# The last store of each projection stage in two token halves, on one core of Trainium2

## The chip, the cores and the metric

The kernel runs on 1 core of one Trainium2 chip. The metric is the device time of one execution in microseconds (us). A core has five engines, each with its own instruction stream: TensorE (PE in the rows; PEld is its weight load), VectorE (DVE), ScalarE (ACT), GpSimd (POOL) and SyncE (SP), which issues every transfer of this kernel. The transfers run on 16 DMA engines. Engines wait for each other with semaphores.

## The reference

A tensor x of 256 x 256 positions with 128 channels in float32 goes through one attention layer along its rows (layer norm, four heads, residual) and then through two triangle multiplications, outgoing and incoming. Each of the two does this:

```python
zn = _layer_norm(z, ln_in_w, ln_in_b)
a = sigmoid(zn @ w_ag + b_ag) * (zn @ w_ap + b_ap)
b = sigmoid(zn @ w_bg + b_bg) * (zn @ w_bp + b_bp)
if outgoing:
    p = einsum('bijc,bkjc->bikc', a, b)
else:
    p = einsum('bjic,bjkc->bikc', a, b)
p = _layer_norm(p, ln_out_w, ln_out_b) @ w_z + b_z
z = z + p * sigmoid(zn @ w_g + b_g)
```

## The kernel before

The program has five stages, with a barrier of all engines between them: attention, then for each triangle multiplication a projection stage (`triangle_projections`, names with `po_` for outgoing and `pi_` for incoming) and a product stage (`triangle_product`, `to_` and `ti_`). A projection stage computes a and b for all tokens and writes them to the HBM tensor `ab`. The product stage loads a and b from there (`load_ab`, lines 895 to 898).

A projection stage works on 128 groups of four tiles of 128 tokens. VectorE's `gated` (line 646) makes the last product of a tile and writes it into one of two buffers `ab_out`, which hold 64 tiles each, that is 16 groups. Each product adds 1 to `ab_set` (which starts at `AB_AHEAD` = 4). SP stores a full buffer with `store(m)`, m from 0 to 7: it waits until 16 more groups are done and issues two DMAs, one for each half of the 128 blocks of channels (line 590). `ab` is laid out as [token half, partition, row half, channel block n, column i, channel pair c]. A store writes, for each partition and each block n, 64 columns x 2 channels x 4 bytes = 512 contiguous bytes, at a pitch of 1 KB. A DMA thus moves 128 partitions x 64 blocks = 8192 runs, 4 MB. VectorE asks on `ab_stored` before it starts to fill a buffer again.

SP's stream is in order: `load(n)` brings in x for eight groups in two DMAs, and after every second load a store is issued. All loads are issued by the time that store 6 is. What stands at the end of the stage is

```python
store(STORES - 1)
for buf in range(2):
    sp.wait_ge(ab_stored[buf], STORES // 2 * 2 * 16 + STORED_AHEAD)
```

with the barrier behind it. The loops over groups run two buffers (32 groups) at a time; the last 32 groups are written out. Some passes of the next groups are done ahead of a group (statistics five groups ahead, normalisation three, transposition one), so the last groups of a stage have less work around them.

Of the kernel before, what the change touches and what calls it, by code (L numbers as in the profile page):

```python
# [465 lines left out]
def triangle_projections(nc, outgoing, x, ab, tokens, ln_w, ln_b, w_parts, b_parts):  # L466
# [7 lines left out]
    JT = T // P  # L474
    HALVES, NCB, CB = ab.shape[2], ab.shape[3], ab.shape[5]
    GI, XI, SI = 4, 32, 64
    G = L * JT // GI
    GS, GX = SI // GI, XI // GI
    STORES, LOADS = G // GS, G // GX
# [3 lines left out]
    ab_v = ab.rearrange("t p h n (s i) c -> t h s p n (i c)", i=SI)  # L483
    tokens_v = tokens[:].rearrange("p v t l -> p v (t l)")

    with ExitStack() as ctx:
        tag = "po_" if outgoing else "pi_"

        def sb(name, shape, dt=F32):
            return ctx.enter_context(nc.sbuf_tensor(tag + name, shape, dt))  # L490
# [4 lines left out]
        def sem(name):  # L495
            return ctx.enter_context(nc.semaphore(tag + name))
# [6 lines left out]
        w_raw, w_gain, bias, w_part, w = (sb(n, [P, NW]) for n in ("w_raw", "w_gain", "bias", "w_part", "w"))  # L503
        w_hi, w_lo = sb("w_hi", [P, NW], F32R), sb("w_lo", [P, NW], F32R)
        x_in = [sb(f"x_in{i}", [P, XI, D]) for i in range(2)]
        ab_out = [sb(f"ab_out{i}", [P, NCB, SI, CB]) for i in range(2)]
# [12 lines left out]
        x_loaded, ab_stored = ([sem(f"{n}{i}") for i in range(2)] for n in ("x_loaded", "ab_stored"))  # L519
        stats_set, mean_set, eps_set, rstd_set, scaled_set, shift_set, xn_set, zT_done, hi_set, lo_set, ab_done, sig_set, ab_set, tokens_set = (sem(n) for n in (  # L520
            "stats_set", "mean_set", "eps_set", "rstd_set", "scaled_set", "shift_set", "xn_set", "zT_done", "hi_set", "lo_set", "ab_done", "sig_set", "ab_set", "tokens_set"))
# [50 lines left out]
        AB_AHEAD, STORED_AHEAD = GI, 1  # L572

        with nc.Block() as block:

            @block.sync
            def _(sp):
                PER_T = L // XI

                def load(n):  # L580
                    for half in (slice(0, XI // 2), slice(XI // 2, XI)):
                        sp.dma_start(x_in[n % 2][:, half, :], x_v[n // PER_T, n % PER_T, :, half]).then_inc(x_loaded[n % 2], 16)

                def store(m):
                    sp.wait_ge(ab_set, (m + 1) * (GS * GI) + AB_AHEAD)
                    t, at = m // (STORES // JT), m % (STORES // JT)
                    per_half = STORES // JT // HALVES
                    middle = NCB // 2
                    for part in (slice(0, middle), slice(middle, NCB)):
                        sp.dma_start(ab_v[t, at // per_half, at % per_half, :, part],  # L590
                                     ab_out[m % 2][:, part, :, :].rearrange("p n i c -> p n (i c)")).then_inc(ab_stored[m % 2], 16)

                load(0)
                sp.dma_start(g_col[:], ln_w.rearrange("(c a) -> c a", a=1)).then_inc(w_loaded, 16)
                sp.dma_start(b_col[:], ln_b.rearrange("(c a) -> c a", a=1)).then_inc(w_loaded, 16)
                for i in range(4):
                    sp.dma_start(w_raw[:, i * D:(i + 1) * D], w_parts[i]).then_inc(w_loaded, 16)
                    sp.dma_start(bias[:, i * D:(i + 1) * D], b_parts[i].rearrange("(a c) -> a c", a=1).to_broadcast([P, D])).then_inc(w_loaded, 16)
                load(1)
                for n in range(2, LOADS):  # L600
                    sp.wait_ge(xn_set, (n - 1) * GX)
                    load(n)
                    if n % 2 == 1:
                        store(n // 2 - 1)
                store(STORES - 1)
                for buf in range(2):
                    sp.wait_ge(ab_stored[buf], STORES // 2 * 2 * 16 + STORED_AHEAD)

            @block.gpsimd
            def _(pool):  # L610
# [609 lines left out]
```

## Time and profile before

| | us |
|---|---|
| median of 3 runs | 4263.28 (4261.51 to 4267.07) |
| the profiled execution's own time | 4265.54 |
| its span, first to last instruction | 4263.7 |
| first projection stage, first load to last store's issue | 1920.3 to 2384.6 |
| second projection stage, first load to last store's issue | 3094.9 to 3553.4 |

The profile is of one execution. Its times count from the start of the span. The medians and the profiled execution differ by 2.3 us, so a step's cost is worked out within the profile and then taken from the median.

### The profile page before, as it was taken

The page shows a single profiled execution, that of the slowest core. Times are in us where ns is not written, and L with a number is a line of the kernel's source. Part 1 is how long each engine was busy: PE and PEld are TensorE (multiplying, and loading weights), DVE is VectorE, ACT ScalarE, POOL GpSimd, SP SyncE. Part 2 cuts the span into 40 slices and gives each one's busy share as a digit, 9 for nine tenths or more (in the row PEclk, how much of TensorE's full clock was granted, in tenths as well). Part 3 has the DMA queues.
Part 4 walks back from the last instruction along what each step waited for, and adds up shares of the span by engine and source line. Part 5 has one row for each costly group of instructions (what it writes and reads, how often), then busy time and mean ns, then how long its engine had stood idle before and what let it go on. Part 6 is the DMA issues. An engine that isn't in the chain of part 4 may idle for free. (4 is left out here: it accounts for less than half of the span.)

```text
span 4263.7 us, 121930 instructions
## 1 busy us (share of the span) xinstructions
PE 3876.6 (91%) x35360; PEld 3333.7 (78%) x35360; DVE 2948.7 (69%) x10981; ACT 3097.5 (73%) x6214; POOL 1879.1 (44%) x3120
## 2 busy tenths in 40 slices
PE   7999999999999999987999589999879995899998
PEld 5777777777777777776777479999767784799997
DVE  4666666666666666657998327777879993377778
ACT  5777777777777777767999447777879993577777
POOL 4444444444444444434444115555644441155556
PEclk9999999999999999998999799999989997999999
DMA  4666666666666666655787799998447777999984
GB/s 120 161 160 164 160 163 161 160 165 159 163 162 160 165 160 162 163 133 145 225 233 222 237 352 343 332 333 285 139 146 222 227 241 241 349 344 331 333 279 138
DMA packets 728658, 910.16 MB, mean 213 GB/s; under 512 B 49056, under 2 KB 413088, under 8 KB 724384
## 3 DMA queue, kind: packets, MB, share of 16 engines
q1 hardware_dynamic: 728480, 908.26, 70.9%
q8 instruction: 53, 0.87, 0.1%
q14 instruction: 125, 1.02, 0.1%
HBM read 471.87 MB, written 234.88 MB: 166 GB/s over the span
## 5 line engine op out<-in xcount | busy, mean ns | idle before, releaser
L252 DVE TENSOR_REDUCE at_row_max<-at_bank_s 128x2 f32<-128x512 f32 x1024 | 704.2, 688 | 522.2 <-PE at_bank_s L369 522.1
L318 ACT ACTIVATE at_pT<-at_bank_sT 128x512 f32<-128x512 f32 x1024 | 594.1, 611 | 89.3 <-PE at_bank_sT L381 89.2
L337 ACT ACTIVATE at_packed<-at_bank_T 32x1024 fp32r<-32x1024 f32 x256 | 260.4, 1017 | 436.3 <-PE at_bank_T L449 436.3
L381 PE MATMUL at_bank_sT<-at_packed 128*128 128x256 f32 x2048 | 446.7, 303 | 88.1 <-ACT at_pT L318 86.4
L369 PE MATMUL at_bank_s<-at_packed 96*128 96x256 f32 x2048 | 503.4, 328 | 1.3 <-DMA at_packed<-at_parts 1.0
L226 POOL TENSOR_TENSOR at_var_eps<-at_mean_var,at_eps 128x2 f32<-128x2 f32 x256 | 49.9, 195 | 969.1 <-DVE at_mean_var L299 969.1
L381 PEld LDWEIGHTS at_bank_sT<-at_packed 128*128 128x128 f32 x2048 | 312.9, 190 | 143.8 <-issue 107.8
L220 POOL TENSOR_SCALAR at_xn<-at_x_in,at_mean_var,at_rstd 128x128 f32<-128x128 f32 x512 | 402.7, 795 | 0.6
L369 PEld LDWEIGHTS at_bank_s<-at_packed 96*128 96x128 f32 x2048 | 333.7, 192 | 15.9 <-DMA at_packed<-at_parts 1.3
L719 ACT ACTIVATE po_xn<-po_x_in,po_rstd_shift 128x128 f32<-128x128 f32 x512 | 295.6, 589 | 23.0 <-POOL po_rstd_shift L633 23.0
L719 ACT ACTIVATE pi_xn<-pi_x_in,pi_rstd_shift 128x128 f32<-128x128 f32 x512 | 297.0, 592 | 20.4 <-POOL pi_rstd_shift L633 20.4
L1075 ACT ACTIVATE to_p_acc<-to_bank_p 128x512 f32 (+1 forms) x128 | 136.6, 1067 | 205.6 <-PE to_bank_p L1141 205.6
L1075 ACT ACTIVATE ti_p_acc<-ti_bank_p 128x512 f32 (+1 forms) x128 | 136.6, 1067 | 205.3 <-PE ti_bank_p L1141 205.3
L1141 PE MATMUL to_bank_p<-to_b_in,to_a_in 128*128 128x128 f32 x2048 | 268.7, 284 | 16.5 <-DMA to_b_in<-ab 15.6
L1141 PE MATMUL ti_bank_p<-ti_b_in,ti_a_in 128*128 128x128 f32 x2048 | 268.8, 284 | 16.4 <-DMA ti_b_in<-ab 15.5
L1141 PEld LDWEIGHTS to_bank_p<-to_b_in,to_a_in 128*128 128x128 f32 x2048 | 253.9, 199 | 24.1 <-issue 17.5
L1141 PEld LDWEIGHTS ti_bank_p<-ti_b_in,ti_a_in 128*128 128x128 f32 x2048 | 253.7, 199 | 24.2 <-issue 19.1
L971 POOL TENSOR_TENSOR ti_y<-ti_gate,ti_x_in 128x512 f32<-128x512 f32 x128 | 163.4, 1276 | 244.9 <-DVE ti_gate L1058 243.7
L971 POOL TENSOR_TENSOR to_y<-to_gate,to_x_in 128x512 f32<-128x512 f32 x128 | 163.4, 1277 | 244.2 <-DVE to_gate L1058 244.2
L398 PE MATMUL at_bank_kq<-at_zT,at_w 128*128 128x256 f32 x1024 | 267.7, 383 | 1.2 <-DVE at_parts L273 0.7
L389 PE MATMUL at_bank_o<-at_pT,at_v 128*32 128x256 f32 x4096 | 268.0, 379 | 0.0
L389 PE MATMUL at_bank_o<-at_pT,at_ones 128*32 128x256 f32 x4096 | 267.9, 379 | 0.0
(206 smaller groups left out, 11311.9 us busy)
## 6 DMA issues: line engine op xcount, KB each, us to landing
at_packed<-at_parts SPq DMA_DIRECT2D x1024, 192.0 KB, 3.3
ab<-po_ab_out SPq DMA_DIRECT2D x16, 4096.0 KB, 23.5
to_a_in<-ab SPq DMA_DIRECT2D x128, 512.0 KB, 5.1
to_b_in<-ab SPq DMA_DIRECT2D x128, 512.0 KB, 6.7
ab<-pi_ab_out SPq DMA_DIRECT2D x16, 4096.0 KB, 23.5
ti_a_in<-ab SPq DMA_DIRECT2D x128, 512.0 KB, 5.0
ti_b_in<-ab SPq DMA_DIRECT2D x128, 512.0 KB, 6.9
at_x_in<-in_x SPq DMA_DIRECT2D x256, 128.0 KB, 2.9
```

Of the source, the lines that this page charges most:

```text
L220: last = nc.gpsimd.tensor_scalar(xn[b][:, t, :], x_in[s.buf(3, 4)][:, t, :], mean_var[b][:, t, 0:1], rstd[b][:, t:t + 1], ALU.subtract, AL ...
L252: nc.vector.tensor_reduce(row_max[s.buf(0)][:, :, h], bank_s[h % 2][:].rearrange("p (t k) -> p t k", t=QT), AX_X, ALU.max).then_inc(row_ma ...
L318: nc.scalar.activation(pT[s.buf(-1)][pair][:, t, :, :].rearrange("p h q -> p (h q)"), bank_sT[t][:], ACT.Exp, scale=SCALE).then_inc(p_set, 1)
L337: nc.scalar.activation(packed[s.buf(0, 4)][MAX_ROWS, :, QUERIES, :], bank_T[MAX_ROWS, T:2 * T].rearrange("p (a t) -> p a t", a=1).to_broad ...
L369: last = nc.tensor.matmul(bank_s[h % 2][:, t * T:(t + 1) * T], packed[b][0:PARTS, h, QUERIES, t * P:(t + 1) * P], packed[b][0:PARTS, h, KE ...
L381: last = nc.tensor.matmul(bank_sT[t][:, i * T:(i + 1) * T], packed[b][:, h, KEYS, t * P:(t + 1) * P], packed[b][:, h, QUERIES, :], start=T ...
L389: last = nc.tensor.matmul(bank_o[HD * h:HD * (h + 1), cols], stationary(t, h), pT[s.buf(-2)][h // 2][:, t, h % 2, :], start=(t == 0), stop ...
L398: last = nc.tensor.matmul(bank_kq[:, i * T:(i + 1) * T], w[:, cols], zT[s.buf(2)][:], start=True, stop=True)
L719: done = nc.scalar.activation(xn[b][:, tile, :], x_in[s.x_buf(3)][:, s.x_pos(3) * GI + tile, :], ACT.Identity, bias=rstd_shift[b][:, 1, ti ...
L971: nc.gpsimd.tensor_tensor(y[b][:], gate[b][:], x_in[j][:], ALU.add).then_inc(y_set, 1)
L1075: nc.scalar.activation(p_acc[quarter % 2][:, :, cols].rearrange("p k c -> p c k"), bank_p[j % 2][:].rearrange("p (c k) -> p c k", c=4), AC ...
L1141: last = nc.tensor.matmul(bank_p[j % 2][:, c * P:(c + 1) * P], a_in[j][:, t, pair, :, one], b_in[j][:, t, pair, :, one], start=(t == 0), s ...
```

## The change

The last store of each projection stage is no longer issued by `store(STORES - 1)` but by a function of its own. It goes in two parts: columns 0 to 31 of the buffer, for which SP waits until eight of the buffer's 16 groups are done, and columns 32 to 63, for which it waits for all 16. Each part is two DMAs, as before one for each half of the channel blocks. A run in HBM is now 32 x 2 x 4 = 256 bytes; the number of runs of a DMA is still 8192, and a DMA moves 2 MB. `ab_stored[1]` counts four DMAs for this store in place of two, and the final wait asks for 32 more on it.

```diff
+                def store_last_by_halves():
+                    m = STORES - 1
+                    t, at = m // (STORES // JT), m % (STORES // JT)
+                    per_half = STORES // JT // HALVES
+                    middle = NCB // 2
+                    to = ab_v[t, at // per_half, at % per_half].rearrange("p n (w k) -> p n w k", w=2)
+                    for w in range(2):
+                        sp.wait_ge(ab_set, m * (GS * GI) + (w + 1) * (GS * GI // 2) + AB_AHEAD)
+                        for part in (slice(0, middle), slice(middle, NCB)):
+                            sp.dma_start(to[:, part, w], ab_out[m % 2][:, part, w * (SI // 2):(w + 1) * (SI // 2), :].rearrange("p n i c -> p n (i c)")).then_inc(ab_stored[m % 2], 16)
...
-                store(STORES - 1)
-                for buf in range(2):
-                    sp.wait_ge(ab_stored[buf], STORES // 2 * 2 * 16 + STORED_AHEAD)
+                store_last_by_halves()
+                sp.wait_ge(ab_stored[0], STORES // 2 * 2 * 16 + STORED_AHEAD)
+                sp.wait_ge(ab_stored[1], (STORES // 2 + 1) * 2 * 16 + STORED_AHEAD)
```

SP's stream at the end of the first projection stage, before (a row is the line, the transfer's destination and source, and the shape; `po_ab_out0` and `po_ab_out1` are the two buffers):

```order
L590 DMA ab<-po_ab_out1 128x64x128 x2
L582 DMA po_x_in0<-x_at 128x16x128 x2
L582 DMA po_x_in1<-x_at 128x16x128 x2
L590 DMA ab<-po_ab_out0 128x64x128 x2
L590 DMA ab<-po_ab_out1 128x64x128 x2
L574 UNCONDITIONAL_BRANCH
```

The same place of the same engine now (new code has moved the later lines down by 11):

```order
L590 DMA ab<-po_ab_out1 128x64x128 x2
L582 DMA po_x_in0<-x_at 128x16x128 x2
L582 DMA po_x_in1<-x_at 128x16x128 x2
L590 DMA ab<-po_ab_out0 128x64x128 x2
L602 DMA ab<-po_ab_out1 128x64x64 x4
L574 UNCONDITIONAL_BRANCH
```

The last two DMAs of 64 columns have become four of 32, with a wait ahead of the first and of the third; what stands ahead of them and behind them is as before.

SP's stream at the end of the second projection stage and the start of the product stage behind it, before:

```order
L582 DMA pi_x_in1<-x_mid 128x2048 x2
L590 DMA ab<-pi_ab_out0 128x64x128 x2
L590 DMA ab<-pi_ab_out1 128x64x128 x2
L574 UNCONDITIONAL_BRANCH
L893 UNCONDITIONAL_BRANCH
L897 DMA ti_a_in0<-ab 128x2x512
L898 DMA ti_b_in0<-ab 128x2x512
```

And now:

```order
L582 DMA pi_x_in1<-x_mid 128x2048 x2
L590 DMA ab<-pi_ab_out0 128x64x128 x2
L602 DMA ab<-pi_ab_out1 128x64x64 x4
L574 UNCONDITIONAL_BRANCH
L904 UNCONDITIONAL_BRANCH
L908 DMA ti_a_in0<-ab 128x2x512
L909 DMA ti_b_in0<-ab 128x2x512
```

Here too only the last store is split; the loads of the product stage still stand behind the final wait and the barrier. The instructions of the other engines are the same, in the same order.

## Rows read from the trace of the kernel before

**Rows 1.** The page: busy time of each engine, its share of the span, instructions.
```profile
PE 3876.6 (91%) x35360; PEld 3333.7 (78%) x35360; DVE 2948.7 (69%) x10981; ACT 3097.5 (73%) x6214; POOL 1879.1 (44%) x3120
```
**Rows 2.** Timeline, end of the first projection stage: start, duration, instruction, [idle before].
```profile
2384.11 0.43 DVE L646 TENSOR_TENSOR po_ab_out<-po_bank_ab,po_sig 128x256 f32<-128x256 f32 x1 [0.27 <-ACT po_sig L728]
2384.56 12.96 SPq L590 DMA_DIRECT2D ab<-po_ab_out  x2
2415.79 0.38 SPq L897 DMA_DIRECT2D to_a_in<-ab  x1
...
2416.97 1.97 PE L1125 MATMUL to_bank_g<-to_ident,tokens 128*128 128x128 f32 x8 [33.31 <-POOL to_ident L951]
```
**Rows 3.** SP's waits, 2325 to 2420 us: us in total, times, longest.
```profile
SPq L607 <- DMA ab<-po_ab_out: 17.5, 1, 17.5
```
**Rows 4.** Line 590 from 2380 to 2420 us: issue to landing of its two DMAs.
```profile
L590 SPq DMA_DIRECT2D ab<-po_ab_out x2: 372/6460/12549, 2384.6 to 2385.0; - x2
...
DMA to landing us min/median/max: 16.0/23.0/30.0
```
**Rows 5.** Timeline of SP, end of the second projection stage.
```profile
3553.41 13.13 SPq L590 DMA_DIRECT2D ab<-pi_ab_out  x2
3584.67 0.38 SPq L897 DMA_DIRECT2D ti_a_in<-ab  x1
```
**Rows 6.** SP's waits, 3490 to 3590 us.
```profile
SPq L607 <- DMA ab<-pi_ab_out: 17.3, 1, 17.3
```
**Rows 7.** Windows: length, busy PE, PEld, DVE, ACT, POOL; PEclk, DMA share, GB/s.
```profile
2386.00:2414.00 28.00, 0.00 (x0) 0.00 (x0) 0.00 (x0) 0.00 (x0) 0.00 (x0) 0.54 0.99 289
2413.00:2415.00 2.00, 0.00 (x0) 0.00 (x0) 0.00 (x0) 0.00 (x0) 0.00 (x0) 0.50 0.74 220
3582.00:3584.00 2.00, 0.00 (x0) 0.00 (x0) 0.00 (x0) 0.00 (x0) 0.00 (x0) 0.50 0.67 201
```
**Rows 8.** DMA from 2386 to 2414 us: packets; share of 16 engines' time.
```profile
DMA packets 15839, 8.10 MB, mean 289 GB/s; under 512 B 16, under 2 KB 15839, under 8 KB 15839
...
q1 hardware_dynamic: 15839, 8.10, 99.2%
```
**Rows 9.** DMA from 2500 to 2510 us, in the first product stage.
```profile
DMA packets 2007, 3.87 MB, mean 387 GB/s; under 512 B 117, under 2 KB 117, under 8 KB 2007
...
q1 hardware_dynamic: 2007, 3.87, 104.6%
```
**Rows 10.** Timeline of VectorE: gated products around group 119 of both stages.
```profile
2357.65 0.75 DVE L646 TENSOR_TENSOR po_ab_out<-po_bank_ab,po_sig 128x256 f32<-128x256 f32 x2
...
2359.17 0.39 DVE L646 TENSOR_TENSOR po_ab_out<-po_bank_ab,po_sig 128x256 f32<-128x256 f32 x1
...
2360.85 0.75 DVE L646 TENSOR_TENSOR po_ab_out<-po_bank_ab,po_sig 128x256 f32<-128x256 f32 x2
...
2364.05 0.74 DVE L646 TENSOR_TENSOR po_ab_out<-po_bank_ab,po_sig 128x256 f32<-128x256 f32 x2
...
2367.24 0.74 DVE L646 TENSOR_TENSOR po_ab_out<-po_bank_ab,po_sig 128x256 f32<-128x256 f32 x2
...
3528.05 0.39 DVE L646 TENSOR_TENSOR pi_ab_out<-pi_bank_ab,pi_sig 128x256 f32<-128x256 f32 x1
```
**Rows 11.** Timeline of SP: issue of store 6 in the first stage.
```profile
2334.00 12.99 SPq L590 DMA_DIRECT2D ab<-po_ab_out  x2
```
**Rows 12.** Windows around the end of store 6's data, both stages.
```profile
2363.00:2364.00 1.00, 1.00 (x6) 0.84 (x5) 1.00 (x4) 1.00 (x5) 0.92 (x2) 1.00 0.90 258
2364.00:2366.00 2.00, 2.00 (x13) 1.66 (x12) 1.93 (x11) 2.00 (x7) 0.49 (x3) 1.00 0.05 15
...
3532.00:3533.00 1.00, 1.00 (x6) 0.80 (x6) 1.00 (x5) 1.00 (x5) 0.90 (x2) 1.00 0.90 263
```
**Rows 13.** Windows after TensorE's restart in the first product stage.
```profile
2430.00:2436.00 6.00, 5.86 (x27) 5.86 (x28) 0.97 (x2) 1.05 (x1) 0.00 (x0) 0.50 0.59 203
2436.00:2440.00 4.00, 4.00 (x35) 4.00 (x34) 0.00 (x0) 2.15 (x2) 0.00 (x0) 0.97 0.93 323
```

## The prediction

> **What bounds the kernel now.** The change touches only the end of the two projection stages, so the page as a whole matters little: TensorE is busy for 91% of the span there [rows 1]. I read next the order of instructions at the end of the first projection stage [rows 2]. Look at the three rows in order: VectorE's last gated product starts at 2384.11 us and takes 0.43, so all of a and b is in SBUF at 2384.54. SP issues the last store at 2384.56. The next thing that SP does is the first load of the product stage, at 2415.79. TensorE stands idle for 33.3 us. Between these two SP rows lies one transfer and a wait for it: the two DMAs take 12.96 us of SP's time and SP then waits 17.5 us at line 607 [rows 3]. So the wait ends at 2384.56 + 12.96 + 17.5 = 2415.02, and the longer landing time, 30.0 us for the second DMA, issued 0.37 us after the first [rows 4], agrees: 2414.9. The exposed store is 30.46 us. The second projection stage has the same tail: 13.13 + 17.3 = 30.43 us, with the next load at 3584.67 [rows 5, 6]. Nothing computes in these 61 us of 4263; whoever shortens them shortens the kernel by as much.
>
> What limits the transfer in the tail is seen in the busy shares [rows 7]: all 16 DMA engines are busy (0.99) and move 289 GB/s. The data stream ends at about 2413 + 0.74 x 2 = 2414.5.
>
> **What a packet costs.** The change doesn't change the bytes; it halves the contiguous run in HBM from 64 x 2 x 4 = 512 B to 256 B and so doubles the packets per byte. So the price of one packet decides. In the pure store stretch [rows 8] 15839 packets of 512 B take 99.2% of 16 engines over 28 us: 0.992 x 16 x 28 / 15839 = 28.06 ns each. The whole last store is 2 x 8192 = 16384 packets, 1024 per engine, hence 1024 x 28.06 ns = 28.73 us of data, and 30.46 - 28.73 = 1.73 us of fixed time (issue to first data, last data to semaphore). The data then start at 2414.5 - 28.73 = 2385.8.
>
> The trace has no 256 B data packets. The nearest other size is the 2 KB packet of the product stage's loads [rows 9]: 1.046 x 16 x 10 us over 2007 packets is 83.4 ns. 117 of those 2007 are small; if they cost nothing, the 1890 others cost 88.6 ns. A straight line from 512 B to 2048 B has a slope of (83.4 - 28.06) / 1536 = 0.0360 or (88.6 - 28.06) / 1536 = 0.0394 ns per byte. Taken down by 256 B this gives 28.06 - 9.2 = 18.8 or 28.06 - 10.1 = 18.0 ns. I take the middle, **18.4 ns**, an estimate from these rows. The two bounds: a packet can't cost less than its share of bytes at the rate already seen for 512 B, 14.0 ns, unless small packets were cheaper per byte, which the 2 KB rows speak against; and, if bytes didn't count at all, it costs what a 512 B packet costs, 28.06 ns.
>
> The Trainium skill ("DMA: Bandwidth & Descriptors", section "Why small descriptors are slow") states a fixed overhead of about 3 cycles per packet beside one cycle for each 32 B; by it a 256 B packet costs (8 + 3) / (16 + 3) = 0.58 of a 512 B one, an estimate of 16.2 ns, and the sum would be 24.2 us in place of the 19.8 us below. The 512 B and 2 KB rows point to a somewhat larger fixed part, so the rows decide.
>
> **Step by step.**
>
> 1. *The first half is issued early.* Its wait asks for 7 x 64 + 32 = 480 columns, that is groups 0 to 119. Counted back from the last product, group 120's first product starts at 2360.85, and group 119's last one at 2359.17, taking 0.39 [rows 10]: released at 2359.56, 25 us before the second half. In the second stage it is 3528.05 + 0.39 = 3528.44.
>
> 2. *It doesn't start there.* Store 6, issued at 2334.00 [rows 11], still occupies every DMA engine: the share is 0.90 in the microsecond to 2364 and then 0.05 [rows 12]. So the first half's data begin at 2363.9 (second stage: 0.90 in the microsecond to 3533, so 3532.9). From there they take 1024 x 18.4 ns = 18.84 us: done at 2382.7, 3 us before the second half's data can begin (2385.8). In the second stage it ends at 3551.7 against 3554.6. The first half is hidden, narrowly. Were that cover gone, each microsecond of it would be paid in full.
>
> 3. *The tail.* The second half is again two DMAs with 1024 packets per engine: 18.84 + 1.73 = **20.57 us** in place of 30.46, so 9.9 us less in each stage.
>
> 4. *SP.* Two more DMAs are issued per stage. SP's time for a pair is 12.99 and 12.96 us [rows 2, 11] for 16384 descriptors; the new pairs have as many descriptors. The first pair occupies SP from 2359.6 to about 2372.6, with all 32 loads of the stage already issued ahead of it and nothing behind it but the second half's wait: no cost. Behind the second pair only the final wait stands, and 12.96 us of issue is less than 18.84 us of data, so issue doesn't become the limit either (at 14.0 ns per packet, 14.4 us, it would not yet).
>
> 5. *Compute beside the early half.* Six to seven more groups now run beside a busy DMA. Group 120's first products start 2360.85 - 2357.65 = 3.20 us after group 119's, with the DMA engines full; with them idle the next two groups are 2367.24 - 2364.05 = 3.19 us apart [rows 10]. Cost nothing; if each of seven groups lost 0.05 us, 0.4 us.
>
> 6. *VectorE's waits.* `ab_stored[1]` gets 32 more, but after the last wait of VectorE on it, so no buffer comes free earlier or later.
>
> 7. *The start of the product stage* shifts as a block. TensorE's granted clock falls to 0.5 (the 1.2 GHz level) after it stops (it averages 0.54 over 2386 to 2414 [rows 7], so all but some 2 us of that stretch are at the low level), and it is still 0.50 at 2430 to 2436 and 0.97 after that [rows 13]. An idle time some 10 us shorter is still over 20 us, far longer than the time the clock took to fall, so I count no gain from it: the low stretch before 2436 comes with the restart.
>
> Sum: 2 x 9.9 = 19.8 us. The profiled execution took 4265.54 us with a span of 4263.7; that becomes 4245.7. It stands 2.3 us above the median of the runs, 4263.28, which becomes **4243.5 us**, 0.46% less. A measurement of this kernel tells changes of over 0.2% (8.5 us) from none.
>
> **The rivals.** With c the cost of a 256 B packet, the cases are stretches of c.
>
> - *Below 21.3 ns* ((2385.8 - 2363.9) / 1024) the first half is hidden, and the tail is 1.73 + 1.024 c. At 14.0 ns the gain is 14.4 us per stage, 4234.5 us; at 18.4 it is my forecast.
> - *From 21.3 to 24.7 ns* the first half spills into the second's time. Both halves then form one queue from 2363.9 with 2048 packets per engine, and its end at 2363.9 + 2.048 c decides. At 23 ns it ends at 2411.0 in place of 2414.5: 3.5 us per stage, 4256.3 us, not to be told from no change. For it: a packet that must be written in part may cost more than the line says. Against it: the line is fitted on sizes on which it needs a fixed part of only some 8 to 10 ns.
> - *Slower, from 24.7 ns on* ((2414.5 - 2363.9) / 2048). If each 256 B packet costs as much as one of 512 B, the one queue ends at 2363.9 + 57.5 = 2421.4, 6.9 us later than now, and in the second stage at 3532.9 + 57.5 = 3590.4 in place of 3582 + 0.67 x 2 = 3583.3 [rows 7], 7.1 us later: **4277.3 us**. For it: no row shows a data packet under 512 B, and the stream holds 289 GB/s with all engines busy, as if packets set it. Against it: the 2 KB packets take three times a 512 B packet, so bytes count. At 56 ns, twice a 512 B packet, the queue would end 64 us later, 4392 us.
> - *No effect:* only if the store were hidden already; TensorE's 33.3 us of idle time rules that out.
>
> The third case is what the Trainium skill's page "DMA: Bandwidth & Descriptors", section "Specifications", speaks for: transfers need at least 512 B for line rate, and below that the DMA engine does a read-modify-write. No row here shows a data packet below that size, so its price stays open.
>
> **How the numbers follow.** Forecast case 0.64; spill without loss 0.14; slower case from 24.7 ns 0.22, of which 0.02 falls within 0.2%. Of the spill case 0.04 (c under 22.6 ns) is still faster by over 0.2%. So faster 0.68, same 0.12, slower 0.20. The range goes from 4234 (bytes alone) to 4266 (no gain, with the spread of the runs); what it leaves out is the slower case, 0.2. The forecast's own range is 4234 to 4252.
>
> **What would show it.** The profile after should have four DMAs of 2 MB per stage at line 602; the first pair issued at about 2359.6; a DMA share near 1 until about 2382.7 with a short gap before the last pair; a packet price of 18 ns in the tail (8192 x 2 packets in 18.8 us); SP's final wait ending 20.6 us after the last issue; the first loads of the two product stages at about 2406 and 3565; the product stages as long as before. The prediction is wrong if the packet price in the tail is over 21 ns, if no gap stands between the halves, or if groups slow down beside the early half.

## The result and the profile after

The changed kernel takes 4247.12 us (median of 6 runs, 4244.6 to 4249.56), the kernel before 4264.25 us (6 runs, 4261.51 to 4271.28): 17.1 us less, a ratio of 0.9958 with a 95% interval of 0.9945 to 0.9971, that is 12.4 to 23.5 us. The profiled execution has a span of 4245.1 us in place of 4263.7, 18.6 us less.

SP's timeline at the end of the first projection stage, beside [rows 2, 11]. New code moves the lines down by 11: 602 is the split store, 618 the final wait, 908 the product stage's first load.

```profile
2332.93 13.00 SPq L590 DMA_DIRECT2D ab<-po_ab_out  x2
2358.51 34.37 SPq L602 DMA_DIRECT2D ab<-po_ab_out  x4
2405.11 0.38 SPq L908 DMA_DIRECT2D to_a_in<-ab  x1
```

The merged row of four hides when the second pair goes. Asked for a later stretch, the same view starts with it; its second-stage twin follows, and then VectorE's last product of group 119:

```profile
2383.52 9.37 SPq L602 DMA_DIRECT2D ab<-po_ab_out  x2
...
3543.98 9.29 SPq L602 DMA_DIRECT2D ab<-pi_ab_out  x2
...
2358.09 0.39 DVE L657 TENSOR_TENSOR po_ab_out<-po_bank_ab,po_sig 128x256 f32<-128x256 f32 x1
```

SP's final waits in the two stages, beside [rows 3, 6]:

```profile
SPq L618 <- DMA ab<-po_ab_out: 11.4, 1, 11.4
...
SPq L618 <- DMA ab<-pi_ab_out: 11.8, 1, 11.8
```

So the tails are 9.37 + 11.4 = 20.77 us and 9.29 + 11.8 = 21.09 us, where they were 30.46 and 30.43. The windows show the early half under the computation and the late half behind it (columns as in [rows 7]):

```profile
2362.00:2363.00 1.00, 1.00 (x6) 0.84 (x5) 1.00 (x5) 1.00 (x5) 0.92 (x2) 1.00 1.01 278
2363.00:2364.00 1.00, 1.00 (x8) 0.78 (x7) 0.93 (x5) 1.00 (x5) 0.22 (x2) 1.00 0.91 227
...
2365.00:2381.00 16.00, 16.00 (x80) 13.26 (x79) 12.06 (x36) 13.98 (x38) 2.93 (x7) 1.00 0.89 218
...
2382.00:2383.00 1.00, 0.62 (x3) 0.18 (x1) 0.54 (x2) 0.69 (x2) 0.00 (x0) 1.00 0.35 84
2383.00:2384.00 1.00, 0.00 (x0) 0.00 (x0) 0.42 (x1) 0.04 (x1) 0.00 (x0) 1.00 0.00 0
...
2386.00:2402.00 16.00, 0.00 (x0) 0.00 (x0) 0.00 (x0) 0.00 (x0) 0.00 (x0) 0.53 0.88 217
...
2403.00:2404.00 1.00, 0.00 (x0) 0.00 (x0) 0.00 (x0) 0.00 (x0) 0.00 (x0) 0.50 0.69 173
```

Store 6 hands over to the early half near 2363, where GB/s falls from 278 to 227. The early half is done at about 2382.4, and the late half's data begin at about 2384.5; between them the DMA engines stand still, so nothing spills into the late half. In the second stage it is the same: the share is 0.01 and 0.04 in the two microseconds from 3543 to 3545. The price of a packet comes from the DMA view of the late stretch, beside [rows 8]:

```profile
DMA packets 13589, 3.47 MB, mean 217 GB/s; under 512 B 13589, under 2 KB 13589, under 8 KB 13589
...
q1 hardware_dynamic: 13589, 3.47, 88.2%
```

One 256 B packet per 16 x 16 us / 13589 = 18.84 ns and engine. The share adds up the packets' own times, 0.882 x 18.84 = 16.6 ns each, where it was 99.2% in the 512 B stream [rows 8]. Whether that leaves room on the engines isn't shown by the share alone: in runs below it reads 1.29 and 1.64, so packets' times can overlap.

Stage by stage (from the first load of a stage, and from the end of its final wait):

| | before, us | after, us | difference |
|---|---|---|---|
| attention, to the first load of the projection | 1920.32 | 1919.61 | -0.7 |
| first projection stage | 2415.02 - 1920.32 = 494.70 | 2404.29 - 1919.61 = 484.68 | -10.0 |
| first product stage | 3094.88 - 2415.02 = 679.86 | 3085.33 - 2404.29 = 681.04 | +1.2 |
| second projection stage | 3583.84 - 3094.88 = 488.96 | 3565.07 - 3085.33 = 479.74 | -9.2 |
| second product stage, to the end of the span | 679.86 | 680.03 | +0.2 |

### The profile page after: what moved, and what is told of

The parts are those of the page before. It is cut to its first block and busy times, and to the rows that moved or that the text cites. A ratio compares the mean times of both kernels' runs of the same rounds, so it can differ in the third digit from the quotient of the medians.

```text
span 4245.1 us, 121934 instructions
## 1 busy us (share of the span) xinstructions
PE 3876.7 (91%) x35360; PEld 3332.7 (79%) x35360; DVE 2945.8 (69%) x10981; ACT 3095.2 (73%) x6214; POOL 1878.8 (44%) x3120
## 5 line engine op out<-in xcount | busy, mean ns | idle before, releaser
L730 ACT ACTIVATE po_xn<-po_x_in,po_rstd_shift 128x128 f32<-128x128 f32 x512 | 282.5, 557 | 22.4 <-POOL po_rstd_shift L644 22.4
L730 ACT ACTIVATE pi_xn<-pi_x_in,pi_rstd_shift 128x128 f32<-128x128 f32 x512 | 283.2, 555 | 21.5 <-POOL pi_rstd_shift L644 21.5
L1152 PE MATMUL ti_bank_p<-ti_b_in,ti_a_in 128*128 128x128 f32 x2048 | 268.9, 284 | 16.2 <-DMA ti_b_in<-ab 15.3
L1152 PEld LDWEIGHTS to_bank_p<-to_b_in,to_a_in 128*128 128x128 f32 x2048 | 254.1, 199 | 24.5 <-issue 18.3
```

What stands on the lines that cost most here:

```text
L730: done = nc.scalar.activation(xn[b][:, tile, :], x_in[s.x_buf(3)][:, s.x_pos(3) * GI + tile, :], ACT.Identity, bias=rstd_shift[b][:, 1, ti ...
L1152: last = nc.tensor.matmul(bank_p[j % 2][:, c * P:(c + 1) * P], a_in[j][:, t, pair, :, one], b_in[j][:, t, pair, :, one], start=(t == 0), s ...
```

## The experiments

The theory: the gain is one tail of packets less in each stage, hidden under the last eight groups, and what is left is 1024 packets per engine at 18.84 ns. The rivals: the smaller DMAs are quicker in themselves; the one queue doesn't feed the engines; the price follows bytes, a floor, or the place of a run within 256 B.

### Both halves at the end

The edit takes the early issue away and keeps the small packets.

```diff
-                        sp.wait_ge(ab_set, m * (GS * GI) + (w + 1) * (GS * GI // 2) + AB_AHEAD)
+                        sp.wait_ge(ab_set, (m + 1) * (GS * GI) + AB_AHEAD)
```

> The last store goes in two token halves, but both wait for the last group; nothing is issued early. Theory (the gain comes from hiding the first half; a 256 B packet costs 18.9 ns, from the 217 GB/s of the tail after the change): the tail is one queue of 2048 packets per engine, 38.6 us, plus 1.7 us of fixed time, 40.3 in place of 30.5 us before, so 9.9 us more in each stage, +19.7 us, about 4284 us. Rival (two DMAs of 2 MB are in themselves quicker than one of 4 MB, early issue adds little): no slower than before, 4264 us or less.

Measured: 4288.22 us against 4269.94 of the kernel before on the same chip, ratio 1.0046 (1.0032 to 1.0060). Its timeline, wait and DMA rows:

```profile
2390.32 28.73 SPq L602 DMA_DIRECT2D ab<-po_ab_out  x4
...
SPq L618 <- DMA ab<-po_ab_out: 11.4, 1, 11.4
...
DMA packets 28871, 7.38 MB, mean 217 GB/s; under 512 B 28871, under 2 KB 28871, under 8 KB 28871
```

The tail is 28.73 + 11.4 = 40.13 us (40.3 expected), and 16 x 34 / 28871 = 18.84 ns per packet over 34 us (2393 to 2427). Splitting alone costs 9.7 us per stage; issuing the first half early turns that into a gain of 9.7. The rival has fallen.

### The late half from two queues

ScalarE issues the second DMA of the last pair.

```diff
-                        for part in (slice(0, middle), slice(middle, NCB)):
+                        for part in (slice(0, middle), slice(middle, NCB))[:2 - w]:
...
+                act.wait_ge(ab_set, (m + 1) * (GS * GI) + AB_AHEAD)
+                act.dma_start(to[:, NCB // 2:, 1], ab_out[m % 2][:, NCB // 2:, SI // 2:, :].rearrange("p n i c -> p n (i c)")).then_inc(ab_stored[m % 2], 16)
```

> As the changed kernel, but ScalarE issues the second of the last two DMAs, so the last half comes from two queues at once. In the tail after the change the DMA share is only 0.88 while packets come at 18.9 ns. Theory A (one queue doesn't feed the engines fast enough; the engine itself needs 0.88 x 18.9 = 16.6 ns): the share goes to 1, the last half takes 17.0 us of data in place of 19.3, the tail is about 18.5 us in place of 20.8, and the time is some 4.5 us under the changed kernel, about 4243 us. Theory B (the gap belongs to the 256 B packet, in the engine or in memory): share 0.88 and 217 GB/s as before, the tail 20.8 us, 4247 us.

Measured: 4254.82 us, ratio 0.9966 (0.9952 to 0.9979) to before, against 0.9958 for the plain change: no gain. The DMA view of its late stretch, 2390 to 2405 us:

```profile
DMA packets 12750, 3.26 MB, mean 218 GB/s; under 512 B 12750, under 2 KB 12750, under 8 KB 12750
...
q10 hardware_dynamic: 6375, 1.63, 44.0%
q1 hardware_dynamic: 6375, 1.63, 43.8%
```

Two queues share the engines evenly and together move what one did. Theory B holds: the pace isn't that of one issuing queue. The Trainium skill ("DMA: Bandwidth & Descriptors", section "Issuing engines are not separate DMA queues") says that transfers from different engines run on the same 16 DMA engines and interleave; the trace agrees, 6375 and 6375 packets at 218 GB/s.

### Four quarters, and their order

Quarters issued as they are done (wait after each 16 columns), and then the same four, all at the end, in the order of columns 0, 32, 16, 48:

```diff
-                    for w in range(2):
-                        sp.wait_ge(ab_set, m * (GS * GI) + (w + 1) * (GS * GI // 2) + AB_AHEAD)
+                    for w in range(4):
+                        sp.wait_ge(ab_set, m * (GS * GI) + (w + 1) * (GS * GI // 4) + AB_AHEAD)
```

```diff
+                    for w in (0, 2, 1, 3):
+                        sp.wait_ge(ab_set, (m + 1) * (GS * GI) + AB_AHEAD)
```

> The last store goes in four token quarters, each issued when its four groups are done; packets of 128 B. Theory (price on a line through 512 B at 28.1 ns and 256 B at 18.9 ns, so 14.3 ns for 128 B): four quarters are one queue of 4096 packets per engine, 58.6 us from the end of store 6, which ends 8 us later than the store of the kernel before: +16 us, about 4280 us, although three quarters of the bytes are issued early. Rival 1 (price falls with the bytes, 9.4 ns): the queue takes 38.6 us and ends 12 us earlier than before in each stage, about 4240 us. Rival 2 (a packet has a floor near 18.9 ns): 77 us of queue, 27 us later in each stage, about 4318 us.

> Four token quarters of 128 B packets, all issued after the last group, in the order of columns 0, 32, 16, 48. In the run with quarters in natural order the stream alternated between about 174 and 109 GB/s. Theory A (the place within 256 B decides: a run that starts at a multiple of 256 B costs 11.8 ns, one that starts 128 B further costs as much as a whole 256 B packet, 18.8 ns): the first two quarters run at 174 GB/s, together 24 us, then the last two at 109 GB/s, together 38.5 us. Theory B (what stands ahead of it in the queue decides, so every second DMA pair is slow): 174 and 109 alternate again. Theory C (descriptors made ahead of time go fast, later ones at the pace at which they are made): fast only at the start of the stream, if at all. By A and B the tail is 62.5 + 1.7 = 64.2 us in place of 30.5, 34 us more in each stage, some 68 us slower than before.

Quarters measured 4293.04 us, ratio 1.0058 (1.0045 to 1.0072): 23 us slower, worse than the 16 of the line's price and better than the floor's 54. Neither fits, because the stream has two speeds. Its GB/s from 2366 to 2422 us in 40 equal slices, two stretches of it, and two of the reordered run:

```profile
GB/s 175 174 101 195 188 174 174 96 113 111 109 113 120 106 112 109 109 109 109 108 109 202 193 174 174 174 174 174 174 167 109 109 109 109 109 109 108 109 108 109
...
2399.00:2407.00 8.00, 0.00 (x0) 0.00 (x0) 0.00 (x0) 0.00 (x0) 0.00 (x0) 0.50 1.64 174
2410.00:2424.00 14.00, 0.00 (x0) 0.00 (x0) 0.00 (x0) 0.00 (x0) 0.00 (x0) 0.50 0.85 109
```

```profile
2388.00:2408.00 20.00, 0.00 (x0) 0.00 (x0) 0.00 (x0) 0.00 (x0) 0.00 (x0) 0.52 1.64 173
2412.00:2446.00 34.00, 0.00 (x0) 0.00 (x0) 0.00 (x0) 0.00 (x0) 0.00 (x0) 0.50 0.87 109
```

In natural order 174 and 109 GB/s alternate (the early quarters with dips and rises where the stream is not yet steady); reordered, the stream runs at 173 for the quarters at columns 0 and 32 and at 109 for those at 16 and 48. The packet counts of these last two windows:

```profile
DMA packets 27090, 3.46 MB, mean 173 GB/s; under 512 B 27090, under 2 KB 27090, under 8 KB 27090
...
DMA packets 28925, 3.70 MB, mean 109 GB/s; under 512 B 28925, under 2 KB 28925, under 8 KB 28925
```

That is 16 x 20 / 27090 = 11.81 ns and 16 x 34 / 28925 = 18.81 ns. Theory A had the two prices from the first of these runs and forecast that they would go with the columns in the second, which they do. A rule of the queue (B) gives the alternation but not the new order, and descriptors made ahead (C: fast only at the start, if at all) don't give the second fast stretch in natural order. The reordered run took 4337.99 us (one run) against 4265.81, 72 us more, 68 expected; its first tail is 52.04 + 11.4 = 63.4 us, 64.2 expected, so some 6 us of the 72 lie elsewhere.

### Uneven cuts

The cut after 24 and after 40 columns:

```diff
-                    for w in range(2):
-                        sp.wait_ge(ab_set, m * (GS * GI) + (w + 1) * (GS * GI // 2) + AB_AHEAD)
+                    for i0, i1 in ((0, 24), (24, SI)):
+                        sp.wait_ge(ab_set, m * (GS * GI) + i1 + AB_AHEAD)
```

> The changed kernel with the cut after 24 columns in place of 32: an early part of 192 B runs and a late part of 320 B runs that starts at byte 192. Theory A (a run is paid by the 256 B blocks that it touches; 320 B from byte 192 touch two whole blocks, so it costs what a 512 B packet costs, 28.1 ns): the late part takes 28.7 us, the tail is 30.4 us as before the change, and the gain is gone: 4264 us against 4264 of before. Theory L (price on a line in bytes: 9.7 ns + 0.0359 ns per byte, 21.2 ns): the late part takes 21.7 us, the tail is 23.4 us, 7 us less than before in each stage, 14 us faster than before.

> The changed kernel with the cut after 40 columns: an early part of 320 B runs, released two groups later, and a late part of 192 B runs that starts at byte 320. Theory A (256 B blocks): the early part (320 B from byte 0, one whole block and a quarter of the next, some 21 to 23 ns) takes 21.7 to 23.5 us from its release, some 7.5 us after that of the even split, to the data by about 2368, and ends at 2389 to 2391, after the last group; the late part costs 18.9 ns, 19.3 us, as in the even split, and begins late: the tail is 24 to 27 us, 7 to 12 us slower over both stages than the even split, so 5 to 10 us faster than before. Theory L (9.7 + 0.0359 per byte: 21.2 and 16.6 ns): early part to 2389, late part 17.0 us: the tail is 22 us, 2 us slower than the even split over both stages, 15 us faster than before.

Cut at 24: 4251.88 us against 4265.81, ratio 0.9964 (0.9950 to 0.9978). Its late pair, its wait, and its DMA rows, first of the late 320 B runs (2390 to 2405 us), then of the early 192 B runs (2367 to 2381):

```profile
2384.97 10.02 SPq L602 DMA_DIRECT2D ab<-po_ab_out  x2
...
SPq L618 <- DMA ab<-po_ab_out: 13.1, 1, 13.1
...
DMA packets 11347, 3.63 MB, mean 242 GB/s; under 512 B 11347, under 2 KB 11347, under 8 KB 11347
...
DMA packets 11909, 2.29 MB, mean 164 GB/s; under 512 B 11908, under 2 KB 11908, under 8 KB 11908
```

The tail is 23.12 us, and 320 B from byte 192 cost 16 x 15 / 11347 = 21.15 ns: Theory L's 23.4 us and 21.2 ns; that a run is paid by the 256 B blocks it touches has fallen. But 192 B cost 16 x 14 / 11909 = 18.81 ns, not the line's 16.6. Cut at 40: 4249.38 us, ratio 0.9964 (0.9952 to 0.9977):

```profile
2383.20 11.71 SPq L602 DMA_DIRECT2D ab<-po_ab_out  x2
...
SPq L618 <- DMA ab<-po_ab_out: 11.3, 1, 11.3
...
DMA packets 11108, 2.13 MB, mean 164 GB/s; under 512 B 11108, under 2 KB 11108, under 8 KB 11108
...
DMA packets 11998, 3.87 MB, mean 242 GB/s; under 512 B 11995, under 2 KB 11995, under 8 KB 11995
```

A tail of 23.01 us, between the theories' 22 and 24: the late 192 B runs (2390 to 2403) cost 16 x 13 / 11108 = 18.72 ns, as for A, the early 320 B runs (2368 to 2384) 21.3 ns, as for L and within A's 21 to 23. A late part with fewer bytes is no shorter, and its larger early part spills: 3 us after the late pair's issue at 2383.20 the stream still runs at the pace of the early one:

```profile
2386.00:2387.00 1.00, 0.00 (x0) 0.00 (x0) 0.00 (x0) 0.00 (x0) 0.00 (x0) 1.00 1.29 240
```

By the tail the even cut is the best of the three (20.77 us against 23.12 and 23.01); the intervals of the three ratios overlap.

### Longer runs from another layout

The kernel before, with four channels side by side in `ab` in place of two (1 KB runs in a whole store):

```diff
-    CI = 2
+    CI = 4
```

> The kernel before (whole last store, issued at the end) with four channels side by side in the stored tensor in place of two, so runs in HBM are 1 KB and the packets half as many. Theory (the tail is packets times price): 512 packets per engine at 46.5 to 48.2 ns (the line of the 512 B and 2 KB rows) take 24.2 us, the tail is 25.9 us in place of 30.5, 4.6 us less in each stage: about 4255 us, if nothing else moves. Rival (the store is limited by bytes, not packets): the tail stays at 30.5 us, 4264 us. What could hide either: the matmuls of the product stages now read at a step of 16 bytes in place of 8, and VectorE writes runs of four; if that cost 10% of the 269 us of matmul in each product stage, it would be +54 us.

Measured: 4674.69 us, ratio 1.0954 (1.0939 to 1.0969). The tail did what was expected: 8.27 + 17.3 = 25.57 us (25.9 expected) from these rows.

```profile
2362.88 8.27 SPq L590 DMA_DIRECT2D ab<-po_ab_out  x2
...
SPq L607 <- DMA ab<-po_ab_out: 17.3, 1, 17.3
```

The product stage paid for it. Its matmuls and weight loads, in the kernel before and then here:

```profile
L1141 PEld LDWEIGHTS to_bank_p<-to_b_in,to_a_in x2048: 192/196/338, 2430.1 to 2962.7; 128*128 128x128 f32 x187
L1141 PE MATMUL to_bank_p<-to_b_in,to_a_in x2048: 274/279/577, 2430.1 to 2962.8; 128*128 128x128 f32 x187
```

```profile
L1141 PEld LDWEIGHTS to_bank_p<-to_b_in,to_a_in x2048: 307/332/337, 2403.8 to 3160.4; 128*128 128x128 f32 x187
L1141 PE MATMUL to_bank_p<-to_b_in,to_a_in x2048: 410/416/598, 2403.8 to 3160.6; 128*128 128x128 f32 x187
```

Read at a step of 16 bytes, the median weight load goes from 196 to 332 ns and the matmul from 279 to 416; the stage's matmuls now span 3160.6 - 2403.8 = 757 us in place of 533. The guess of 10% in the expectation was far too small. The Trainium skill ("SBUF — State Buffer", section "Door 1: The DMA port swizzle") says that reads of SBUF need at least two hits in each 16-byte line for full bandwidth; 8-byte steps give two, 16-byte steps one, and the trace agrees. The same passage names four float32 values as a step that is still free; that step is the 16 bytes here, and the 416 ns against 279 decide against it.

### All of them on one scale

From the issue of store 6 to the end of the final wait in the first stage, and the whole kernel's medians:

| kernel | chain, us | against before, x 2 | median against before |
|---|---|---|---|
| before | 2415.02 - 2334.00 = 81.02 | | |
| the change | 2404.29 - 2332.93 = 71.36 | -19.3 | -17.1 |
| late half from two queues | 2408.15 - 2336.43 = 71.72 | -18.6 | -15.1 |
| cut at 24 | 2408.09 - 2334.44 = 73.65 | -14.7 | -13.9 |
| cut at 40 | 2406.21 - 2332.65 = 73.56 | -14.9 | -16.4 |
| both halves at the end | 2430.45 - 2339.79 = 90.66 | +19.3 | +18.3 |
| quarters | 2426.39 - 2333.91 = 92.48 | +22.9 | +23.1 |
| quarters, reordered (one run) | 2448.40 - 2334.44 = 113.96 | +65.9 | +72.2 |

The chain of the store accounts for each kernel's time within 4 us, and for the single reordered run within 6.3. No version here beats the change.

## Why the prediction was right

1. *Early release:* 2358.09 + 0.39 = 2358.48, SP's issue at 2358.51, 25.0 us before the second pair. As predicted (this execution runs 1.1 us earlier than that of before).
2. *Behind store 6, and hidden:* the data begin near 2363 and end at about 2382.4, and the gap is there: 2.1 us in place of the 3 worked out. The packets' higher price makes 0.45 us of the difference.
3. *The tail:* 20.77 and 21.09 us where 20.57 was predicted; this is the term that was mis-sized. The packet costs 18.84 ns, not 18.4: 1024 x 0.44 ns = 0.45 us in each stage. The gain per stage is 9.7 and 9.3 us, not 9.9. That the price came so close was partly luck: the line was drawn through loads of 2 KB and stores of 512 B, and it ends just below 256 B, as 192 B cost 18.8 ns where the line gives 16.6.
4. *SP:* the first pair took about what was said (2360.6 + 10.85 = 2371.4). The second took 9.37 us, not 12.96. That step missed, and cost nothing, as SP had nothing else to do.
5. *Compute:* from group 119's end to the last product's end it is 2383.07 + 0.42 - 2358.48 = 25.01 us, before 2384.54 - 2359.56 = 24.98. The early half is free.
6. *VectorE:* the first stage up to the last store's issue takes 2383.52 - 1919.61 = 463.9 us, before 2384.56 - 1920.32 = 464.2: no new wait.
7. *The product stages* were to shift as a block: +1.2 and +0.2 us, so nearly. The granted clock comes back as late after the first load as before: 0.50 and then 0.84 in the windows below, 19 to 21 us after 2405.11, where before the step lay 20 us after 2415.79 [rows 13].

```profile
2418.00:2424.00 6.00, 5.09 (x24) 4.80 (x24) 1.62 (x3) 0.35 (x1) 0.00 (x0) 0.50 0.70 261
2424.00:2426.00 2.00, 2.00 (x16) 2.00 (x16) 0.00 (x0) 0.70 (x1) 0.00 (x0) 0.84 0.57 166
```

The sum was 19.8 us; the two tails give 9.7 + 9.3 = 19.0, the profiled span 18.6, the medians 17.1, with 19.8 inside the interval. One mark that the prediction set was wrong: it expected a DMA share near 1 under 256 B packets, and it is 0.88.

The slower rival needed a packet of 24.7 ns or more. The rule behind it, in the Trainium skill ("DMA: Bandwidth & Descriptors", section "Specifications"), holds in direction: 256 B runs move 217 GB/s where 512 B runs move 290. But the two packets don't cost the same, and that decides. The 3 cycles per packet of the Trainium skill ("DMA: Bandwidth & Descriptors", section "Why small descriptors are slow") gave an estimate of 16.2 ns. A packet's own time by the DMA share, 16.6 ns, is close to it, but the distance between packets, 18.84 ns, is what the tail is made of, so the measurement decides against the estimate.

## What to carry to other kernels

A transfer that stands alone at a barrier can be cut so that part of it goes under the last computation, and its worth is not the bytes moved forward but the price of the packets left at the end: work out packets per engine times price, for the whole queue since the last gap, and cut only as far as the early part still ends before the late one is ready. Here one cut gained 17 us and three cuts lost 23: four quarters are one queue of 4096 packets per engine, whose packets cost 11.8 and 18.8 ns, and it ends later than the whole store did.

## What the runs showed of the hardware that was not expected

- Store packets per engine cost 28.06 ns at 512 B, 21.2 at 320 B, 18.84 at 256 B, all near one line, and 18.7 to 18.8 at 192 B: a floor. A run of 128 B costs 18.8 ns too if it starts 128 B into a block of 256 B, but 11.8 if it starts at a multiple of 256 B; the share then reads 1.64, so the packets' times overlap. A run of 320 B costs the same from byte 0 and from byte 192. Whether the place in HBM or in SBUF counts wasn't tried (both had the same offset here). In both orders the lower 128 B of a block are written before the upper, so that a second write into a block is the dear one isn't ruled out at 128 B; at 192 B and 320 B the first and the second part cost the same (18.8 and 18.7, 21.3 and 21.2). What sets the floor stays open.
- With 256 B packets the DMA share stays at 0.88 from one queue and from two. The share is no measure of full engines: it is 0.99 at 512 B and 1.29 at 320 B.
- TensorE's operands at a step of 16 bytes: +49% per matmul and +69% per weight load.
- With 1 KB runs the projection stages up to the last store's issue got shorter too: 2362.88 - 1918.33 = 444.6 us in place of 464.2, and 3743.17 - 3292.77 = 450.4 in place of 458.5, though there only the stores' runs and VectorE's writes into their buffer changed. VectorE's waits for x show where most of it went, before and then with 1 KB runs:

```profile
L655 DVE BATCH_NORM_STATS2 po_stats<-po_x_in 128x6 f32<-128x128 f32 x512 | 110.5, 279 | 36.3 <-DMA po_x_in<-x_at 30.8 <-issue 5.4
```

```profile
L655 DVE BATCH_NORM_STATS2 po_stats<-po_x_in 128x6 f32<-128x128 f32 x512 | 110.3, 278 | 19.6 <-DMA po_x_in<-x_at 13.8 <-issue 5.6
```

  The wait fell by 30.8 - 13.8 = 17.0 us in the first stage, and by 19.7 - 11.5 = 8.2 in the second. The loads of x stand behind the stores in SP's one queue, so shorter stores are the likely reason; no run tested that by itself.
- A layout that keeps TensorE's step of 8 bytes and has longer runs wasn't found.
